# Attention and routing of a small audio tower: queries read from PSUM, keys summed by accumulating transposes, scale and shift on ScalarE

**Profile.** One profiled execution on the slowest core, in us unless ns is written; L12 is line 12 of the kernel. 1 busy time (PEld: TensorE's weight loads), 2 busy tenths in 40 slices (PEclk: granted clock), 3 DMA queues, 4 the chain that ended last, 5 costly groups with the idle time before them and its releaser, 6 DMA issues.

```text
span 118.5 us, 1991 instructions
## 1 busy us (share of the span) xinstructions
PE 94.7 (80%) x585; PEld 77.3 (65%) x586; DVE 81.8 (69%) x249; ACT 29.9 (25%) x104; POOL 53.8 (45%) x56
## 2 busy tenths in 40 slices
PE   6999949446899996759678879449999999999900
PEld 6999727336698875549566769424766677659800
DVE  1099895999874897989997566004767787878450
ACT  1300122400101305422433540026244433511000
POOL 5023730999200298748968577000156655660000
PEclk9999999985559999995999985999999999999985
DMA  3929999999999900000001021033122211004304
GB/s 89 251 119 391 417 407 419 291 292 440 406 456 393 344 23 0 0 0 23 0 23 45 0 76 45 25 91 84 39 75 56 73 49 49 16 30 116 125 0 111
DMA packets 7646, 17.45 MB, mean 147 GB/s; under 512 B 916, under 2 KB 5147, under 8 KB 7126
## 3 DMA queue, kind: packets, MB, share of 16 engines
q1 hardware_dynamic: 6276, 15.09, 35.6%
q0 software_dynamic: 736, 1.23, 3.2%
q10 hardware_dynamic: 626, 1.03, 3.0%
HBM read 9.77 MB, written 7.87 MB: 149 GB/s over the span
## 4 chain that ended last, share of the span: by engine, by line
DVE 33%; PE 29%; issue 12%; DMA 10%; POOL 9%; ACT 1%; POOLq 1%; DVEq 1%; SPq 1%
DVE prod L274 8%; DVE osum L704 8%; PE ps L906 7%; PE ps L1008 6%; POOL ybuf L423 6%; DMA yb<-ybuf 4%; PE ps L853 3%; DMA disp<-pay,slot 3%; POOL disp L394 2%; PE ps L1021 2%; DMA ybuf<-ys,yi 2%; DMA xs<-disp 2%; PE ps L883 2%; DVE pay L682 1%; POOL rstd L368 1%
## 5 line engine op out<-in xcount | busy, mean ns | idle before, releaser
L853 PE MATMUL ps<-zeros 128*128 128x128 f32 x152 | 24.6, 322 | 1.2 <-DVE zeros L561 1.2
L853 PEld LDWEIGHTS ps<-zeros 128*128 128x128 f32 x152 | 22.7, 233 | 0.8 <-DVE zeros L561 0.8
L423 POOL DMA_INDIRECT ybuf<-ys,yi x13 | 12.8, 984 | 19.3 <-DVE ys L790 13.1
L906 PE MATMUL ps<-prod,cst 128*80 128x128 f32 x100 | 16.4, 322 | 4.5 <-DVE prod L274 4.5
L906 PEld LDWEIGHTS ps<-prod,cst 128*80 128x80 f32 x100 | 14.0, 181 | 5.9 <-DVE prod L274 5.4
L1008 PE MATMUL ps<-expW,xsT 128*128 (+1 forms) x34 | 17.7, 604 | 0.2 <-issue 0.2
L778 DVE TENSOR_TENSOR hid<-sg,ps 128x256 f32<-128x256 f32 x17 | 7.2, 421 | 11.6 <-ACT sg L515 10.9
L286 POOL TENSOR_TENSOR prodv<-v,pn 128x1280 f32<-128x1280 f32 x4 | 9.5, 2369 | 11.3 <-DVE pn L688 10.6
L394 POOL DMA_INDIRECT disp<-pay,slot x10 | 10.2, 1022 | 5.4 <-issue 3.3
L274 POOL TENSOR_TENSOR prod<-qT,kT 128x1280 f32<-128x1280 f32 x3 | 9.7, 3267 | 4.7 <-DVE qT L634 4.7
L704 DVE TENSOR_REDUCE osum<-prodv 128x128 f32<-128x1280 f32 x5 | 11.7, 2338 | 0.0
(11 more groups left out here) (132 smaller groups left out, 147.8 us busy)
## 6 DMA issues: line engine op xcount, KB each, us to landing
expW<-expert_w_dram SPq DMA_DIRECT2D x4, 1536.0 KB, 25.1
disp<-blank SPq DMA_DIRECT2D x1, 5240.0 KB, 18.6
xs<-disp SPq DMA_DIRECT2D x17, 65.5 KB, 1.8
cst<-table_dram ACTq DMA_DIRECT2D x1, 655.0 KB, 5.8
ybuf<-zeros SPq DMA_DIRECT2D x1, 640.0 KB, 28.8
xw<-first_dram SPq DMA_DIRECT2D x1, 480.0 KB, 3.4
yb<-ybuf SPq DMA_DIRECT2D x1, 384.0 KB, 3.0
iota<-toks_dram SPq DMA_DIRECT2D x1, 320.0 KB, 28.3
```

The lines of the kernel that those rows point to most:

```text
L423: nc.gpsimd.indirect_dma_start(out=ybuf, out_offset=bass.IndirectOffsetOnAxis(ap=yi[:, u:u + 1], axis=0), in_=ys[:, u, :], in_offset=None, ...
L853: mm(ps[:, bank, 0:P], zeros[:, :], zeros[:, :], start=True, stop=True)
L906: last = mm(o, cst[:, w:w + S * H], prod[:, i, k * P:(k + 1) * P], start=False, stop=(k == S - 1))
```

**Timings so far.**

- median of 3 runs: 119.84 us (119.78 to 120.68)
- span of the profiled execution: 118.5 us (no separate time of this execution is given)
- VectorE busy: 81.8 us (69%)
- TensorE busy, matmuls: 94.7 us (80%)
- GpSimd busy: 53.8 us (45%)
- ScalarE busy: 29.9 us (25%)
- chain that ended last: VectorE 33%, TensorE 29%, issue 12%, DMA 10%, GpSimd 9%
- chain, costliest lines: VectorE prod 8%, VectorE osum 8%, TensorE scores 7%, TensorE gate and up 6%, GpSimd ybuf 6%

**Computes.**

```python
h = _L0_tok_ref(x, W, b, gamma, beta)            # patches @ W + b, layer norm
h = h + _L0_attn_ref(_layernorm(h), ...)         # B=64, S=10, E=128, H=8, D=16
h = h + _L0_ffn_ref(_layernorm(h), ...)          # E=16, F=256, TOP_K=2
# attention
scores = einsum('bhqd,bhkd->bhqk', q, k) / sqrt(d)
attn = softmax(scores - dist2 / (2 * sigma ** 2), axis=-1)
out = einsum('bhqk,bhkd->bhqd', attn, v)  ->  @ out_proj_w.T + out_proj_b
# experts
top_vals, top_idx = top_k(x @ router_w.T, 2); weights = softmax(top_vals)
y = sum over the two experts of  weight * ((silu(x @ wg) * (x @ wu)) @ wd)
```

**Change tried.**

- The queries stay in PSUM, their bias added by a matmul of a bias row; VectorE makes the products of tiles 0 to 3 reading the query from PSUM, GpSimd makes only tile 4's, from a small copy.
- The scores' maximum, exponent and normalisation are done in place in the scores' PSUM bank. VectorE makes the weighted values of tiles 1, 3 and 4 (weights read from PSUM), GpSimd those of tiles 0 and 2.
- The sum over the ten keys is ten transposes on TensorE that accumulate in one bank, in place of VectorE's reduction and the single transpose.
- Scale and shift of the stream's layer norm are made by four small ScalarE activations (Ln, Copy, Exp, Copy) in place of GpSimd's three operations. VectorE copies the second normalised row instead of ScalarE computing it again.
- Ranks are taken from the one-hots of both choices side by side (no mask), and summed straight into the integer slot. The clock-keeping matmuls of this stretch are gone, and the engines' orders of calls are new.

```diff
-        def products(engine, i, a=0, b=S):
+        def products(engine, i, query, a=0, b=S):
...
-                qT[:, i * P:(i + 1) * P].rearrange("p (r b) -> p r b", r=2).unsqueeze(1)
+                query.rearrange("p (r b) -> p r b", r=2).unsqueeze(1).broadcast_to([P, b - a, 2, B]),
...
+        def weights_of(i):
+
+            return ps[:, SCORES[i], 0:S * H]
...
@@ gpsimd
-            for i in range(EARLY, T):
-                products(nc.gpsimd, i).then_inc(prod_ready, 1)
...
+            products(nc.gpsimd, T - 1, qT[:, :]).then_inc(prod_ready, 1)
+
+            pool.wait_ge(v_ready, 1)
+            for n, i in enumerate(ON_POOL):
+                pool.wait_ge(pn_ready, n + 1)
+                weighted_values(nc.gpsimd, i, pn[:, n, :]).then_inc(pv_ready, 1)
...
@@ scalar
+            def normalised(t):
+
+                act.wait_ge(stats_ready, t + 1)
+                nc.scalar.activation(lnv[:, t:t + 1], mv[:, t, 1:2], ACT.Ln, bias=eps[:, :]).then_inc(al, 1)
+                nc.scalar.activation(negm[:, t:t + 1], mv[:, t, 0:1], ACT.Copy, scale=-1.0)
+                act.wait_ge(al, 3 * t + 1)
+                nc.scalar.activation(rstd[:, t:t + 1], lnv[:, t:t + 1], ACT.Exp, scale=-0.5).then_inc(al, 1)
+                act.wait_ge(al, 3 * t + 2)
+                nc.scalar.activation(nmr[:, t:t + 1], negm[:, t:t + 1], ACT.Copy,
+                                     scale=rstd[:, t:t + 1]).then_inc(al, 1)
...
@@ vector
-            nc.vector.tensor_scalar(qT[:, :], ps[:, 2:4, :].rearrange("p a b -> p (a b)")[:, 0:TOK],
-                                    cst[:, C_BQKV:C_BQKV + 1], None, ALU.add).then_inc(q_ready, 1)
...
+            def multiply(i, a, b):
+                products(nc.vector, i, ps[:, QUERIES, i * P:(i + 1) * P], a, b).then_inc(prod_first, 1)
...
-            def sum_keys(i):
-                nc.vector.tensor_reduce(osum[:, i % 2, :], prodv[:, i % 2, :].rearrange("p (k c) -> p c k", k=S),
-                                        AX_X, ALU.add).then_inc(osum_ready, 1)
...
+            def slots(t):
...
+                nc.vector.tensor_tensor(cum[:, t, :, :], filled(t), oh[:, t, :, :], ALU.add).then_inc(cum_ready, 1)
...
+                rank = ps[:, SCORES[t], 2 * P:2 * P + TOPK * E].rearrange("p (j e) -> p j e", j=TOPK)
                 need(mark(nc.vector.tensor_tensor(
+                    spick[:, t, :, :, :], oh[:, t, :, :].unsqueeze(2).broadcast_to([P, TOPK, TOPK, E]),
+                    rank.unsqueeze(1).broadcast_to([P, TOPK, TOPK, E]), ALU.mult)))
...
+                    nc.vector.tensor_reduce(slot[:, t, :], spick[:, t, :, :, :].rearrange("p j i e -> p j (i e)"),
+                                            AX_X, ALU.add).then_inc(slot_ready, 1)
...
@@ tensor
-            keep_clock(24)
+            for a, n in ((0, 4), (4, 1)):
+                mm(ps[:, QUERIES + a // 4, 0:n * P], tokB[:, D:2 * D],
+                   ones[:, :].unsqueeze(1).broadcast_to([P, n, P]), start=True, stop=False)
+            keep_clock(19)
...
-            def heads_T(i):
-
-                pe.wait_ge(osum_ready, i + 1)
-                nc.tensor.transpose(ps[:, HEADS, 0:P], osum[:, i % 2, :], ident).then_inc(o_ps, 1)
...
+            def sum_keys(i):
...
+                for k in range(S):
+                    last = mm(ps[:, HEADS[i % 2], 0:P], prodv[:, i % 3, k * P:(k + 1) * P], ident,
+                              is_transpose=True, start=(k == 0), stop=(k == S - 1))
+                last.then_inc(o_ps, 1)
```

More of the change, by code:

```diff
@@ L108, in audio_tower @@
         nmr = sb("nmr", [P, T])
+        lnv = sb("lnv", [P, T])
+        negm = sb("negm", [P, T])
+        eps = sb("eps", [P, 1])
         pg = sb("pg", [P, T, D])
@@ L257, in audio_tower @@
         routeW = cst[:, C_WROUTE:C_WROUTE + E]
[L260 to L266, removed]
+        KEYS, VALUES, QUERIES = 0, 2, 6
+        SCORES = (5, 0, 4, 3, 6)
+        HEADS, ROUTE = (1, 7), 2
+        IDLE = 5
+        FREED = 7
+        ON_POOL = (0, 2)
         GATE, ROWS_T, HID_T, RESULT = (0, 1, 3, 4), 5, 6, (7, 2)
@@ L398, in scale_and_shift @@
[L398 to L409, removed]
@@ L422, in scatter @@
+            pool.wait_ge(s_filled, 16)
+            for t in range(T):
+                pool.wait_ge(slot_ready, t + 1)
+                for j in range(TOPK):
+                    nc.gpsimd.indirect_dma_start(
+                        out=disp, out_offset=bass.IndirectOffsetOnAxis(ap=slot[:, t, j:j + 1], axis=0),
+                        in_=pay[:, j, t, :], in_offset=None).then_inc(s_disp, 16)
             def scatter(u, done):
@@ L451, in _ @@
             act.wait_ge(qk_ps, 1)
[L452 removed]
+            nc.scalar.activation(kT[:, :], ps[:, KEYS:KEYS + 2, :].rearrange("p a b -> p (a b)")[:, 0:TOK],
                                  ACT.Identity, bias=cst[:, C_BQKV + 1:C_BQKV + 2]).then_inc(k_ready, 1)
+            act.wait_ge(qk_ps, 2)
+            nc.scalar.copy(qT[:, :], ps[:, QUERIES + 1, 0:P]).then_inc(q_ready, 1)
             act.wait_ge(v_ps, 1)
@@ L465, in take_scores, with exponent @@
                 nc.scalar.copy(sT[:, i, :], ps[0:S * H, SCORES[i], P:2 * P]).then_inc(sT_ready, 1)
-            def normalised(t, n):
-                act.wait_ge(nmr_ready, t + 1)
-                nc.scalar.activation(pay[:, n, t, 0:D], stream_ps(t), ACT.Identity,
-                                     bias=nmr[:, t:t + 1], scale=rstd[:, t:t + 1]).then_inc(x2_ready, 1)
-            for i in range(2):
+            def exponent(i):
+                act.wait_ge(sub_ready, i + 1)
+                nc.scalar.activation(weights_of(i), weights_of(i), ACT.Exp).then_inc(exp_ready, 1)
@@ new lines, in take_normal, with odds @@
+            def take_normal(t):
+                act.wait_ge(x2T_ps, t + 1)
+                nc.scalar.copy(x2T[:, t, :], ps[:, ROUTE, 0:P]).then_inc(x2T_ready, 1)
+            def odds(t):
+                act.wait_ge(top_ready, t + 1)
+                nc.scalar.activation(ed[:, t:t + 1], top[:, t, 0:1], ACT.Exp, bias=top[:, t, 1:2],
+                                     scale=-1.0).then_inc(ed_made, 1)
+                act.wait_ge(ed_made, t + 1)
+                nc.scalar.activation(ed1[:, t:t + 1], ed[:, t:t + 1], ACT.Identity,
+                                     bias=ones[:, 0:1]).then_inc(ed_ready, 1)
@@ L474, in _ @@
+            for i in range(3):
                 take_scores(i)
                 exponent(i)
[L476 to L503, removed]
@@ new lines, in _ @@
+            take_heads(0)
+            take_scores(3)
+            take_heads(1)
+            exponent(3)
+            normalised(0)
+            take_normal(0)
+            take_scores(4)
+            take_heads(2)
+            odds(0)
+            exponent(4)
+            normalised(1)
+            take_normal(1)
+            take_heads(3)
+            odds(1)
+            normalised(2)
+            take_heads(4)
+            take_normal(2)
+            odds(2)
+            for t in range(3, T):
+                normalised(t)
+                take_normal(t)
+                odds(t)
@@ L504, in _ @@
+            for t in range(T):
+                act.wait_ge(slot_ready, t + 1)
+                nc.scalar.copy(h2[:, t, :], stream_ps(t)).then_inc(h2_ready, 1)
             nc.scalar.activation(actw[:, :], ones[0:1, 0:1], ACT.Silu)
@@ L720, in _ @@
+            for i in range(3):
+                multiply(i, 0, S // 2)
+                multiply(i, S // 2, S)
             minus_max(0)
-            softmax_and_slots(0, -1)
-            weighted = weigh(0)
+            multiply(3, 0, S // 2)
+            softmax(0)
+            multiply(3, S // 2, S)
             minus_max(1)
-            for j in range(T + 2):
-                if j < T:
-                    if j == 0:
-                        need(weighted)
-                    else:
-                        dve.wait_ge(pv_ready, j)
-                    sum_keys(j)
-                if j == 1:
-                    minus_max(3)
-                if j == 0:
-                    softmax_and_slots(1, -1)
-                    minus_max(2)
-                else:
-                    softmax_and_slots(j + 2, j - 2)
-                if j < T:
-                    stream_stats(j)
-                if j == 0:
-                    softmax_and_slots(2, -1)
-                if 1 <= j <= T:
-                    route(j - 1)
-                if j >= 1 and j + 3 < T:
-                    minus_max(j + 3)
+            softmax(1)
@@ new lines, in _ @@
+            weigh(1)
+            minus_max(2)
+            softmax(2)
+            stream_stats(0)
+            minus_max(3)
+            stream_stats(1)
+            softmax(3)
+            weigh(3)
+            route(0)
+            minus_max(4)
+            slots(0)
+            softmax(4)
+            weigh(4)
+            stream_stats(2)
+            route(1)
+            slots(1)
+            stream_stats(3)
+            route(2)
+            stream_stats(4)
+            slots(2)
+            for t in range(3, T):
```

(48 more changed lines are left out.)

243 lines of the change are left out of this document (88 added, 155 removed).

**Forecast.** The prediction took VectorE, and what GpSimd does to it, to bound the kernel between 20 and 73 us. Its sum was 119.8 - 6.5 - 7.5 - 1 + 1 = 105.8 us, range 102.5 to 110.5.

**After the run.** Faster: a run takes 9.4% less time than it did.

The kernel after takes 108.69 us (median of 4 runs, 108.07 to 109.35), the kernel before beside it 119.81 us: ratio 0.906, 95% interval 0.899 to 0.913. That is 11.1 us less. In a second series, beside other kernels, the same kernel took 108.13 us against 120.18 us, ratio 0.902 (0.894 to 0.909). Executions of one kernel fall into faster and slower ones; the medians here are of all executions, the ratios and intervals of the faster ones alone.

A forecast was written before the change was run, and what follows sets the result against it.

The forecast's parts named there:

- Queries from PSUM: VectorE's half products at the start of the stretch: query operand in PSUM ends the wait for GpSimd, about 6.5 us earlier.
- Work off VectorE should shorten the stretch: 41.5 to 73.1 us: key sums leave VectorE for accumulating transposes, two weightings come to it, net about 7.5 us.
- ScalarE's four steps cost what GpSimd's three did: Stream's layer norm: scale and shift on ScalarE costs about what it did on GpSimd, 1.4 us.
- Casts and GpSimd's last dispatches, 1 us: Dropping the casts, the row offsets' separate copy and the backlog of GpSimd's last dispatches gives 1 us.
- TensorE's lower clock, plus 1 us: Routing tail: fewer clock-keeping matmuls can leave TensorE at its lower clock, costing 1 us.
- the opposite extreme: Half clock through fifty transposes and expert stage, queues convoying, PSUM operands still waiting: near 122 us; slower by over 1% 0.02.
- Four terms: Whole kernel: gains of 6.5, 7.5 and 1 us and a loss of 1 us, taken from 119.8 us to 105.8 us.
- what follows it, taken as unchanged: Tail from the last dispatch, which takes 3.16 us to land, and the expert stage: no change expected.
- the two large terms: Half products with queries in PSUM, about 6.5 us earlier; key sums off VectorE with new weightings, net about 7.5 us.

**Why the prediction was right, and where its reasons were not.**

The prediction was 105.8 us, range 102.5 to 110.5 us, faster by over 1% with 0.96; measured were 108.69 us, 11.1 us less than before. The time lies in the range, 2.9 us above the likeliest value.

The main cause of the measured gain: between the query and key matmuls and the last dispatch the kernel needs 40.5 us instead of 53.7 us, 13.1 us less. Of that, 6.4 us come from VectorE reading the queries from PSUM. The other 6.7 us come from the rest of the change together: the key sum taken off VectorE, the norm's scale and shift on ScalarE, no clock-keeping matmuls in the stretch, and new orders of calls. These parts lean on each other and can't be added up: the key sum alone gave nothing in the old kernel, while undone in the new one it costs 7.8 us of the stretch, and scale and shift undone there cost 2.6 us. The new orders were not run alone.

**Queries from PSUM, said to be worth 6.5 us: right in cause, and in size for the stretch.** With only the place of VectorE's query operand changed (and the queries' bias left out), its half products took 0.82 us instead of 3.34 us beside three unchanged GpSimd products, and the stretch was 6.4 us shorter. The kernel took 115.6 us against 120.7 us (ratio 0.960, 0.954 to 0.967), which is 4.8 us; in the profile the stretch began 2.2 us later, and the first expert blocks ran at a lower clock. With the operand put back into SBUF in the kernel after, the one half product that met GpSimd's took 3.16 us, the others 0.81 us. The Trainium skill, "GPSIMD Engine Reference", section 1, "Specifications", states that GpSimd's SBUF interfaces are shared with VectorE and that VectorE instructions with two SBUF inputs contend for them; both runs agree.

**Work off VectorE should shorten the stretch, together with the new weightings 7.5 us: this step failed as reasoned.** The prediction took it from VectorE being busy for 26.6 of 31.6 us, with 9.2 us of key sums on the chain (the chain has 9.1 us). With the key sum alone replaced by transposes the kernel took 121.4 us against 120.7 us (ratio 1.002, 0.987 to 1.017): 11.7 us of work gone, nothing gained. On top of the queries in PSUM it was worth 1.6 us of the stretch and 2.7 us of time (ratio 0.928 instead of 0.960). The traces show why: in the old kernel the rank of one tile, the key sum, ScalarE's copy, the projection and the statistics of a later tile, and the routing of the next form one closed round trip. TensorE's ranks come 5.1 to 5.8 us apart with the key sum on VectorE and 5.0 to 5.1 us apart without it, only that VectorE is then idle for 2.4 us of each. For the last tile, which has no key sum to wait for, the old kernel needs 3.3 us and the edited one 5.1 us. A high busy share had hidden that the engine's work mostly filled a wait. In the new kernel the same replacement counts: undone there, it made the kernel 115.4 us (ratio 0.960 against 0.906) and the stretch 7.8 us longer.

**What the prediction left out made up for it, and that is luck.** Behind the queries the prediction had 7.5 us net, and 6.7 us were measured, but not for its reason. With queries and key sum both changed the old kernel still needs 45.7 us for the stretch, the kernel after 40.5 us. Of these 5.1 us, 4.4 us lie between the slots of tiles 1 and 4: 15.2 us in the one, 10.8 us in the other, 5.1 against 3.6 us a tile. Three things differ there. The first is the order of calls. The second is six clock-keeping matmuls a tile, 0.83 us in the old round trip, which the kernel after drops; over three tiles that is 2.5 us at most, an estimate from their duration, as no run took them out alone. The third is scale and shift on ScalarE: put back on GpSimd in the kernel after, the last two tiles are 4.8 us apart instead of 3.6 us; added to the old kernel with both parts it took the last distance from 5.1 to 3.3 us, though the stretch as a whole stayed at 46.1 us, because other tiles came later in that execution. The split of the weighting makes no difference in time (all five on GpSimd in the kernel after: 107.96 us). That order matters is shown only beyond the change: with ScalarE's and TensorE's calls of the last tiles interleaved further, and nothing else, the kernel takes 105.1 us, at 2.1 us a tile. How much of the 5.1 us is order stays open, and the softmax in its bank, VectorE's products of tiles 2 and 3 and the ranks from both one-hots are not separated from it either; the last tile's scores are at hand 21.6 us into the stretch in the old kernel with both parts and 21.9 us in the new one, so what gains lies behind them, in the routing.

**ScalarE's four steps cost what GpSimd's three did, so nothing was to be gained: right for the steps, not for where they wait.** From the statistics to the normalised row it takes 1.4 us by way of GpSimd and 1.3 us by way of ScalarE when neither queues. But on GpSimd they queue with the dispatches: put back there in the kernel after, the stretch was 2.6 us longer. The times (109.14 us, ratio 0.912, 0.902 to 0.922) do not separate the two.

**Casts and GpSimd's last dispatches, 1 us: about right.** From the last tile's slots to the start of the last dispatch it is 3.5 us before and 1.8 us after.

**TensorE's lower clock, plus 1 us: about right.** The granted clock is 1.00 up to 43.9 us and 0.79 from there to the last dispatch; the kernel before has 0.89 to 0.91 there. Clock-keeping matmuls in the last two tiles took 0.8 us off the stretch, but the time stayed the same (108.03 us). The prediction feared the opposite extreme, half clock through all fifty transposes; the first thirty of them ran at a granted clock of 1.00.

**The sum.** Four terms gave 14 us; the stretch gave 13.1 us, and what follows it, taken as unchanged, 0.9 us more. The first profile of the kernel after lost 2.5 us ahead of the stretch, where TensorE took 0.21 us instead of 0.12 us an instruction for the first tiles' projection and was at half clock for the key projection. The prediction had no term for it, and it is chance of the execution: in a second profile of the same kernel it was absent and the span 104.8 us instead of 107.0 us. Variants of the old kernel in which nothing ahead of the stretch is edited show it too (query and key matmuls ending at up to 21.6 us), which makes the difference of two single profiles (11.5 us of span, 13.7 us with the second profile) less certain than the stretch. Of the two large terms one was right for its reason and the other by what it did not count, so the range was met partly by luck.

**What to carry to other kernels.**

Where VectorE and GpSimd work at the same time, look for VectorE operations with two SBUF inputs that end when a GpSimd instruction ends; moving one operand to PSUM frees them at once (0.82 us instead of 3.34 us here). Look then at the next small operation with two SBUF inputs: with the queries alone in PSUM, the softmax's normalisation, 128x80, was held up in its turn until GpSimd's last product was done, 2.54 us instead of 0.24 us. Do not price work taken off a busy engine by its busy share: follow one tile's round trip through all engines, with the clock-keeping matmuls in it, because in a fixed order of calls the engine's work may only fill a wait. Here the removal paid only in a kernel whose orders of calls and other parts were changed too. Compare traces by a stretch that starts behind the part in which the clock rises; here it was the same within 0.03 us in two executions whose spans differed by 2.2 us.

**What the runs showed of the hardware.**

- VectorE waits until a GpSimd instruction has ended and is not merely slowed: one half product per GpSimd product took 3.16 to 3.5 us, the others 0.81 us. GpSimd's products were slowed less, 3.46 us instead of 2.89 us. Small operations are hit too, also a cast with one input: in the run with scale and shift on ScalarE in the old kernel, VectorE's casts of 128x2 elements took 0.22 us (median), but one of them 1.71 us. It began at 41.04 us and ended at 42.75 us, GpSimd's weighting ran from 40.36 to 42.73 us. In the kernel before a product of 128x1 elements with two SBUF inputs ran from 56.88 to 58.54 us beside a weighting that ended at 58.52 us. The casts' line and the weighting's:

```profile
L709 DVE CAST idxf<-topi x5: 169/219/1712, 41.0 to 62.8; 128x2 f32<-128x2 uint32 x5
```

```profile
40.36 2.37 POOL L287 TENSOR_TENSOR prodv<-v,pn 128x1280 f32<-128x1280 f32 x1 [1.70 <-DVE pn L687]
```

  Other small operations beside a weighting were not slowed; what decides it stays open.

- The point at which TensorE's clock rises and falls is not the same in every execution of one kernel. In one of two profiles the projection of the first two tiles took 0.21 us an instruction instead of 0.12 us, which is 1.2 us in all (the row of the granted clock reads 1.00 there all the same), and the key projection 2.07 us at a granted clock of 0.50 instead of 1.12 us at 1.00, with the same instructions before them. The Trainium skill, "TensorE: Matmul & The Clock Gate", section "What's actually happening", says that the transition varies from run to run with where the kernel starts against a free-running window. The two profiles agree that it varies, here by more than the half microsecond that the section gives: full pace is reached at 7.4 us in the one and at 5.0 us in the other.
- Accumulating transposes of fp32 data hold TensorE for 0.11 us each when fed, ten of them for 1.1 us (1.25 us from the first start to the last end), where VectorE's strided reduction of the same 128x1280 tile takes 2.34 us. With thirty of them among 180 TensorE instructions the granted clock stayed at 1.00 from 22.0 to 43.9 us.
